# Four of eight first-pass blocks turned by VectorE squares and a DRAM round trip instead of TensorE

### What does this kernel compute?

```python
t_eff = jnp.clip(t[0], 1e-08, None)
x_spec = jnp.einsum('nk,nc->kc', evecs, x)
coefs = jnp.exp(-evals * t_eff)[:, None]
out = jnp.einsum('nk,kc->nc', evecs, coefs * x_spec)
return _layernorm(x + out, axis=-1)
```

### What does the change do?

Blocks 0 to 3 of the first pass (`MOVED`) are no longer turned by TensorE. VectorE transposes each of the four PSUM banks in squares of 32 x 32 into `x_raw` (two banks ahead of unit 50, two ahead of unit 51). GpSimd's DMA queue writes each block of 256 KB to the DRAM tensor `spectra` and reads it back in four transfers, so that spectrum rows lie on partitions. GpSimd multiplies by `coef` into `y_full`, ScalarE rounds it to `y_hi` and VectorE takes the rest to `y_lo`, block b ahead of its unit 61 + b. The rows of the second pass's matrix and the entries of `evals` are reordered on the host to the order of rows that this gives. `x_turned` goes to `x_raw` too, so its four loads move from units 60 to 63 to units 70, 86, 102 and 118. Blocks 4 to 15 are turned by TensorE as before.

```diff
+MOVED = 4
+Q = 32
...
+        def turns(b):
+
+            return b - MOVED + 1
+
+        def squares_due(u):
+
+            return [b for b in range(MOVED) if HEAD + SPLIT - 1 + b // 2 == u]
+
+        def moved_due(u):
+
+            return [b for b in range(MOVED) if PHASE - SPLIT + b == u]
+
+        def spec(b):
+
+            return x_raw[:, b * W:(b + 1) * W]
+
         def due(u, lag):
 
-            return [b for b in range(2 * BLOCKS) if turned_after(b) + lag == u]
+            return [b for b in range(MOVED, 2 * BLOCKS) if turned_after(b) + lag == u]
...
             def load_x_turned(n):
 
-                sp.wait_ge(x_lo_ready, len(X_ENDS) - 1)
+                sp.wait_ge(y_full_ready, MOVED)
                 part = slice(n * N // X_PARTS, (n + 1) * N // X_PARTS)
                 sp.dma_start(x_raw[:, part], x_turned[:, part]).then_inc(x_turned_loaded, 16)
...
-                if u >= PHASE - T and u < PHASE - T + X_PARTS:
-                    load_x_turned(u - PHASE + T)
+                if u >= PHASE + RAW and (u - PHASE - RAW) % (2 * PER_BLOCK) == 0 and u < PHASE + RAW + X_PARTS * 2 * PER_BLOCK:
+                    load_x_turned((u - PHASE - RAW) // (2 * PER_BLOCK))
...
             def take_sums(b):
 
                 act.wait_ge(lo_used, last_unit(b) + 1)
-                if b >= 2:
-                    act.wait_ge(turned, b - 1)
+                if b >= MOVED + 2:
+                    act.wait_ge(turned, turns(b - 2))
                 nc.scalar.activation(sums[:, b % 2], ps_acc[:, bank(b)], ACT.Copy).then_inc(sums_ready, 1)
 
+            def round_moved_y(b):
+
+                act.wait_ge(y_full_ready, b + 1)
+                nc.scalar.activation(y_hi[:, b * W:(b + 1) * W], y_full[:, b % 2], ACT.Copy).then_inc(moved_hi_ready, 1)
+
             def round_y(b):
 
-                act.wait_ge(turned, b + 1)
+                act.wait_ge(turned, turns(b))
...
+                for b in moved_due(u):
+                    round_moved_y(b)
...
+            def write_squares(b):
+
+                pool.wait_ge(squares_ready, b + 1)
+                nc.gpsimd.dma_start(spectra[b], spec(b)).then_inc(spectra_written[b % 2], 16)
+
+            def read_rows(b):
+
+                pool.wait_ge(spectra_written[b % 2], 16 * (b // 2 + 1))
+                by_quarter = spectra[b].rearrange("(q k) (a e) -> a k q e", k=Q, e=C)
+                for a in range(T):
+                    nc.gpsimd.dma_start(spec(b)[a * Q:(a + 1) * Q].rearrange("k (q e) -> k q e", e=C), by_quarter[a])\
+                        .then_inc(spec_loaded[b % 2], 16)
+
+            def scale_rows(b):
+
+                pool.wait_ge(spec_loaded[b % 2], 16 * T * (b // 2 + 1))
+                if b == 0:
+                    pool.wait_ge(coef_ready, 1)
+                if b >= 2:
+                    pool.wait_ge(moved_lo_ready, b - 1)
+                by_tile = spec(b).rearrange("p (q m c) -> p m q c", m=T, c=Q)
+                for m in range(T):
+                    k = b * T + m
+                    y = nc.gpsimd.tensor_scalar(y_full[:, b % 2, m * C:(m + 1) * C].rearrange("p (q c) -> p q c", c=Q),
+                                                by_tile[:, m], coef[:, k:k + 1], None, ALU.mult)
+                y.then_inc(y_full_ready, 1)
+
+            write_squares(0)
+            write_squares(1)
+            for b in range(MOVED):
+                read_rows(b)
+                if b + 2 < MOVED:
+                    write_squares(b + 2)
+            for b in range(MOVED):
+                scale_rows(b)
...
+            def turn_squares(b):
+
+                dve.wait_ge(lo_used, HEAD)
+                if b == 0:
+                    dve.wait_ge(x_lo_ready, len(X_ENDS) - 1)
+                nc.vector.transpose(spec(b), ps_acc[:, b]).then_inc(squares_ready, 1)
+
+            def low_moved_y(b):
+
+                dve.wait_ge(moved_hi_ready, b + 1)
+                part = slice(b * W, (b + 1) * W)
+                nc.vector.tensor_tensor(y_lo[:, part], y_full[:, b % 2], y_hi[:, part].bitcast(F32), ALU.subtract)\
+                    .then_inc(moved_lo_ready, 1)
+
             def low_y(b):
 
-                dve.wait_ge(y_hi_ready, b + 1)
+                dve.wait_ge(y_hi_ready, turns(b))
...
-                dve.wait_ge(turned, b - 1)
-                if g == 0:
-                    dve.wait_ge(x_turned_loaded, 16 * X_PARTS)
+                dve.wait_ge(turned, turns(b - 2))
+                if g % 2 == 0:
+                    dve.wait_ge(x_turned_loaded, 16 * (g // 2 + 1))
...
+                for b in squares_due(u):
+                    turn_squares(b)
                 for b in due(u, SPLIT - 1):
                     if b >= BLOCKS:
                         add_x(b - BLOCKS)
+                for b in moved_due(u):
+                    low_moved_y(b)
...
-                    pe.wait_ge(sums_ready, b + 1)
+                    pe.wait_ge(sums_ready, turns(b))
                 else:
                     pe.wait_ge(added, b - BLOCKS + 1)
-                if 1 <= b <= BLOCKS:
-                    pe.wait_ge(y_lo_ready, b)
+                if MOVED < b <= BLOCKS:
+                    pe.wait_ge(y_lo_ready, turns(b - 1))
...
-                elif q == 0 and b > WIDE:
-                    pe.wait_ge(sums_ready, b - 1 if b >= BLOCKS else 1)
+                elif q == 0 and b >= BLOCKS:
+                    pe.wait_ge(sums_ready, turns(b - 2))
+                elif q == 0 and b == BLOCKS - 1:
+                    pe.wait_ge(squares_ready, 1)
                 if u < HEAD:
                     pe.wait_ge(x_hi_ready, x_piece(head(u, T - 1)[0]) + 1)
-                if b == BLOCKS:
-                    pe.wait_ge(y_lo_ready, q + 1)
+                if b == BLOCKS and q < MOVED:
+                    pe.wait_ge(moved_lo_ready, q + 1)
+                elif b == BLOCKS:
+                    pe.wait_ge(y_lo_ready, turns(q))
...
+    order = np.arange(N).reshape(BLOCKS, T, T, Q)
+    order = np.concatenate([order[:MOVED].transpose(0, 2, 1, 3).ravel(), order[MOVED:].ravel()])
...
-        "a_rows": tiles(adj.T),
-        "evals": np.ascontiguousarray(evals.reshape(N // P, P).T),
+        "a_rows": tiles(adj.T[order]),
+        "evals": np.ascontiguousarray(evals[order].reshape(N // P, P).T),
...
+    spectra = nc.dram_tensor("spectra", (MOVED, P, W), F32).ap()
```

More of the change, by code:

```diff
@@ L32, with build @@
 X_PARTS = 4
+MOVED = 4
+Q = 32
 EPS = 1e-5
 T_MIN = 1e-8
-def build(nc, x, x_turned, a_wide, a_cols, a_rows, evals, t, out):
+def build(nc, x, x_turned, a_wide, a_cols, a_rows, evals, t, spectra, out):
     ctx = ExitStack()
@@ L59, in build @@
         part_sums = sb("part_sums", [P, HALF])
+        y_full = sb("y_full", [P, 2, W])
         ident = sb("ident", [P, P])
@@ L91, in build @@
         turned = sem("turned")
+        squares_ready = sem("squares_ready")
+        spectra_written = [sem(f"spectra_written{i}") for i in range(2)]
+        spec_loaded = [sem(f"spec_loaded{i}") for i in range(2)]
+        y_full_ready = sem("y_full_ready")
+        moved_hi_ready = sem("moved_hi_ready")
+        moved_lo_ready = sem("moved_lo_ready")
         y_hi_ready = sem("y_hi_ready")
@@ L397, in row_stats @@
             def row_stats(g):
-                dve.wait_ge(turned, BLOCKS + g + 1)
+                dve.wait_ge(turned, turns(BLOCKS + g))
                 if g >= 1:
@@ L447, in last_rows @@
                 add_first_half()
-                dve.wait_ge(turned, 2 * BLOCKS)
+                dve.wait_ge(turned, turns(2 * BLOCKS - 1))
                 dve.wait_ge(mean_ready, g)
@@ L628 @@
         args.append(nc.dram_tensor(f"in_{name}", a.shape, mybir.dt.from_np(a.dtype), kind="ExternalInput").ap())
+    spectra = nc.dram_tensor("spectra", (MOVED, P, W), F32).ap()
     result = nc.dram_tensor("out_0", (BLOCKS, P, T * C), F32, kind="ExternalOutput").ap()
-    build(nc, *args, result)
+    build(nc, *args, spectra, result)
     got = run_bass_kernel_spmd(nc, [arrays], core_ids=[0]).results[0]["out_0"]
```

### What did one profiled run look like?

The page is one execution under the profiler, slowest core; times in us unless marked ns, Lnnn a source line. Parts: engine busy times, 40 slices in busy tenths (PEclk is TensorE's granted clock), DMA queues, the critical chain, the costliest instruction groups (busy, mean ns, idle before and its releaser), DMA issues.

```text
span 371.3 us, 4382 instructions
## 1 busy us (share of the span) xinstructions
PE 362.8 (98%) x1628; PEld 299.4 (81%) x1628; DVE 331.7 (89%) x318; ACT 271.2 (73%) x223; POOL 0.7 (0%) x6
## 2 busy tenths in 40 slices
PE   7899999999999999999999999999999999999994
PEld 5688888878888888888888888888888888888884
DVE  3899889899889987999989998999989999998984
ACT  4887777788697777898977786766767766767741
POOL 0000000000000000000000000000000000000000
PEclk9899999999999999999999999999999999999999
DMA  7999999999999999999999999999999999999700
GB/s 236 413 411 409 423 419 410 423 422 420 421 422 420 422 420 420 413 379 423 423 421 395 420 360 372 425 341 426 379 407 385 358 418 342 430 387 394 304 26 28
DMA packets 23637, 140.82 MB, mean 379 GB/s; under 512 B 2880, under 2 KB 3392, under 8 KB 8768
## 3 DMA queue, kind: packets, MB, share of 16 engines
q1 hardware_dynamic: 23616, 140.54, 94.3%
HBM read 138.43 MB, written 2.10 MB: 378 GB/s over the span
## 4 chain that ended last, share of the span: by engine, by line
PE 96%; DMA 2%; SPq 1%; DVE 1%; ACT 0%; issue 0%; DVEq 0%
PE ps_acc L546 31%; PE ps_acc L549 31%; PE ps_acc L557 31%; PE ps_turn L501 2%; DMA raw<-in_a_wide 2%; PE ps_acc L508 1%; SPq L227 0%; ACT a_hi L255 0%; DVE stat L386 0%; SPq L197 0%; PE ps_acc L516 0%; DVE mean_var L435 0%; DVE rows L417 0%; DVE sums L382 0%; DVEq L39 0%
## 5 line engine op out<-in xcount | busy, mean ns | idle before, releaser
L342 DVE TENSOR_TENSOR a_lo<-raw,a_hi 128x2048 fp32r<-128x2048 f32 (+2 forms) x162 | 293.7, 1840 | 28.5 <-ACT a_hi L255 26.7
L255 ACT ACTIVATE a_hi<-raw 128x2048 fp32r<-128x2048 f32 (+2 forms) x162 | 250.1, 1559 | 71.1 <-PE ps_acc L549 40.6
L546 PE MATMUL ps_acc<-a_hi,x_hi 128*128 128x512 f32 x256 | 101.4, 396 | 2.7 <-ACT a_hi L255 2.7
L549 PE MATMUL ps_acc<-a_hi,x_lo 128*128 128x512 f32 x256 | 100.7, 393 | 0.0
L546 PE MATMUL ps_acc<-a_hi,y_hi 128*128 128x512 f32 x252 | 98.9, 392 | 0.0
L549 PE MATMUL ps_acc<-a_hi,y_lo 128*128 128x512 f32 x252 | 98.1, 389 | 0.0
L557 PE MATMUL ps_acc<-a_lo,x_hi 128*128 128x512 f32 x256 | 69.4, 391 | 0.0
L557 PE MATMUL ps_acc<-a_lo,y_hi 128*128 128x512 f32 x252 | 67.4, 389 | 0.0
L546 PEld LDWEIGHTS ps_acc<-a_hi,x_hi 128*128 128x128 f32 x256 | 48.4, 189 | 13.8 <-issue 2.8
L557 PEld LDWEIGHTS ps_acc<-a_lo,x_hi 128*128 128x128 f32 x256 | 48.3, 189 | 10.7 <-DVE a_lo L342 0.4
L549 PEld LDWEIGHTS ps_acc<-a_hi,x_lo 128*128 128x128 f32 x256 | 48.5, 190 | 9.9 <-DVE x_lo L334 0.2
(11 more groups left out here) (39 smaller groups left out, 42.3 us busy)
## 6 DMA issues: line engine op xcount, KB each, us to landing
raw<-in_a_rows SPq DMA_DIRECT2D x64, 1024.0 KB, 8.6
raw<-in_a_wide SPq DMA_DIRECT2D x36, 1024.0 KB, 12.1
raw<-in_a_cols SPq DMA_DIRECT2D x16, 1024.0 KB, 9.9
raw<-in_a_wide SPq DMA_DIRECT2D x22, 512.0 KB, 12.4
x_raw<-in_x_turned SPq DMA_DIRECT2D x4, 512.0 KB, 9.6
out<-rows SPq DMA_DIRECT2D x7, 256.0 KB, 8.1
raw<-in_a_wide SPq DMA_DIRECT2D x4, 256.0 KB, 3.3
x_raw<-in_x SPq DMA_DIRECT2D x2, 512.0 KB, 13.1
```

The lines of the kernel that those rows point to most:

```text
L255: nc.scalar.activation(a_hi[:, u % SPLIT, span(u, h)], raw[:, u % RAW, span(u, h)], ACT.Copy)\
L342: nc.vector.tensor_tensor(a_lo[:, u % SPLIT, span(u, h)], raw[:, u % RAW, span(u, h)], a_hi[:, u % SPLIT, span(u, h)].bitcast(F32), ALU.su ...
L546: nc.tensor.matmul(acc, side_hi[:, tile], part, start=k == 0, stop=False)
L549: mm = nc.tensor.matmul(acc, side_lo[:, tile], part, start=False, stop=False)
```

### How long did it take before?

| | before |
|---|---|
| time, median of 3 runs | 373.91 us (373.02 to 374.04) |
| time of the profiled execution | 373.1 us |
| span of the profiled execution | 371.3 us |
| TensorE (PE) busy | 362.8 us, 98% |
| VectorE (DVE) busy | 331.7 us, 89% |
| ScalarE (ACT) busy | 271.2 us, 73% |
| GpSimd (POOL) busy | 0.7 us |
| DMA moved | 140.82 MB, mean 379 GB/s |
| share of the chain that ended last | PE 96%, DMA 2% |

### Did it help?

The kernel now needs 1.6% more time.

The changed kernel takes 378.94 us (median of 6 runs, 378.41 to 380.15), the kernel before in the same comparison 373.58 us (373.02 to 374.78). The ratio is 1.0155, with a 95% interval of 1.014 to 1.017: slower by 5.4 us. The profiled execution has a span of 376.9 us against 371.3 us.

The account below looks back on a forecast made before the run. TensorE, busy 98% of the span, was taken to set the time. Four turns worth 1.95 us off 373.91 us give 371.95 us; with the round trip's timing open, it predicted 372.2 us, range 371.2 to 377.0.

Parts of the forecast that it names:

- The gain: On TensorE: four turns are removed, each costing 0.49 us, together worth 1.95 us.
- VectorE's lump of squares: On VectorE: squares taken in one lump of 2.4 us, absorbed by split parts kept three units of 2.72 us ahead.
- VectorE would have less to do in all: On VectorE: sixteen rests of 342 ns (5.5 us) go; four transposes and four subtractions, about 4.8 us, come.
- I expect it to be just enough: From unit 47's end to ScalarE's unit 61: about 27 us just suffice for twenty GpSimd transfers and the scaling.
- The other side: GpSimd's scaling: held up by VectorE's subtractions, sixteen multiplications take 29 us, giving about 377 us; chance of slower 0.30.
- The price of the stall: On TensorE: some 5 us of ScalarE's wait for `y_full` reach it once the spare units are used up.
- the DMA traffic was balanced against the turned `x` that leaves: DMA queues, 145 to 170 us: 2 MB more, 5 us at 403 GB/s, but 2 MB of turned x leave.

### Why was the prediction wrong?

**The main cause.** The kernel became 5.4 us slower (ratio 1.0155) mainly because the scaled rows of the moved blocks, `y_full`, reached ScalarE too late. GpSimd scaled only after all twenty transfers of the round trip, from 169.15 us on, and its 16 multiplications took 18.0 us. ScalarE, which makes the split parts in order, waited 3.3 us for block 2, and TensorE stood still for 2.77 us and then ran at half clock. With the whole change, but the scaling put between the transfers and four buffers instead of two, the kernel took 374.62 us against 372.91 us before: the same transfers and multiplications, and 3.7 of the 5.4 us are gone. With no round trip at all, but the scaling held back, it took 377.57 us against 373.08 us before. GpSimd started 2.3 us later there than in the changed kernel, but block 2 reached ScalarE at the same time (185.06 us against 185.18 us) and TensorE stood still for 2.57 us at the same place. A second cause shares in the delay: the round trip made the matrix's loads late. In the changed kernel GpSimd could start block 2 only when VectorE had freed a buffer, which hung on a load of 18.14 us, and this came 0.47 us after GpSimd was free itself.

**The gain: right in size, lost again.** The forecast was that four turns of TensorE are worth 1.95 us. In a kernel that left out the round trip and scaled early TensorE was 1.85 us ahead at the turn after unit 60 (177.03 us against 178.88 us). In the changed kernel, too, 1.93 us had come by the turn after unit 56, before the first wait. The kernel that left out the round trip lost its lead within the next four units, since block 2 could be scaled only when VectorE freed one of two buffers, and took 373.13 us, the time of the kernel before.

**VectorE's lump of squares: right.** It was forecast that VectorE could take four transposes near 0.6 us each without a stall. They came in two pairs with a subtraction between, of 1.31 us and 1.30 us, and TensorE did not wait in the changed kernel until 171 us. That VectorE would have less to do in all did not come: the four new subtractions took 0.68 to 0.77 us each, and it was busy for 332.4 us against 331.7 us.

**The step that failed: "I expect it to be just enough".** This was said of the round trip and the scaling together, for which there are about 27 us up to ScalarE's unit 61. The issue of the transfers alone took 26.4 us, from 142.71 to 169.12 us, because each read waits for its write (8.2 us to landing) and GpSimd issues in order. The scaling stood behind it in the same order and took 18.0 us more, up to 187.66 us: 45 us in all, where 27 us were there for the first block and some 35 us for the last, which is wanted three units later. No duration stood behind that step. The rows themselves were back in time: where ScalarE and VectorE scaled them, ScalarE never waited for one. What was missing is the sum of the two terms. With no transfers, a late start (170.82 us) and only a quarter of the multiplications the kernel took 373.12 us, and with no transfers, an early start and all of the multiplications 373.13 us, so neither term alone made the kernel slower than before.

**The other side: the mechanism was named, and came, but its size is partly luck.** It was said that GpSimd's multiplications might each be held up by VectorE's long subtractions, for about 377 us, but this was given as the less likely case. Each of the 16 waits was taken as 1.84 us, 29 us in all, where the multiplications took 18.0 us; the late start behind the transfers, the late loads and the clock, which are not in that sum, made up for it. In the trace a multiplication takes 592 ns at the least, 602 ns in the median and 2921 ns at most (the line that scales, in the changed kernel: min/median/max ns):

```profile
L385 POOL TENSOR_SCALAR y_full<-x_raw,coef x16: 592/602/2921, 169.2 to 187.1; 128x128 f32<-128x128 f32 x16
```

Two that were held, and VectorE's subtractions beside them, from the timeline (start us, us):

```profile
172.01 2.47 DVE L410 TENSOR_TENSOR a_lo<-raw,a_hi 128x2048 fp32r<-128x2048 f32 x1 [1.21 <-ACT a_hi L280]
172.55 2.40 POOL L385 TENSOR_SCALAR y_full<-x_raw,coef 128x128 f32<-128x128 f32 x1
...
182.30 2.37 DVE L410 TENSOR_TENSOR a_lo<-raw,a_hi 128x2048 fp32r<-128x2048 f32 x1
182.75 2.40 POOL L385 TENSOR_SCALAR y_full<-x_raw,coef 128x128 f32<-128x128 f32 x1
```

These two end 0.47 and 0.48 us after VectorE's subtraction (174.95 after 174.48, 185.15 after 184.67). So not every multiplication waits: four of the 16 took 2.40 us or more, and a block of four took 4.5 us on average (18.0 / 4) instead of 2.4 us. The section on who interferes with whom in the Trainium skill's page "SBUF — State Buffer" says that a VectorE instruction with two SBUF inputs contends with a GpSimd instruction that reads SBUF, and that the second one blocks until the first is done. The trace agrees, with 2.40 us for an instruction that takes 0.60 us alone. The same trace has VectorE instructions with one tensor in PSUM and one in SBUF, and a multiplication beside them was not held:

```profile
178.44 1.11 DVE L433 SCALAR_TENSOR_TENSOR y_lo<-ps_turn,coef,y_hi 128x128 fp32r<-128x128 f32 x4
...
178.69 1.18 POOL L385 TENSOR_SCALAR y_full<-x_raw,coef 128x128 f32<-128x128 f32 x2 [0.47 <-DVE y_lo L425]
```

But these are short (0.28 us each), and no run gave VectorE a long subtraction with one SBUF tensor, so the cause of the hold is read from the alignment and not isolated.

**Two terms that were left out.** The price of the stall was given as 5 us, with the clock left out. After 2.77 us of idleness TensorE's granted clock was 0.50 from 190 to 192 us, and eight matmuls took 3.51 us instead of 1.82 us. And the DMA traffic was balanced against the turned `x` that leaves, as if bytes alone counted. But the DMA engines moved less in that stretch: 368 and 309 GB/s from 150 to 160 and from 160 to 170 us, against 403 and 394 GB/s before. Loads of the first pass's last blocks landed after a median of 11.7 us instead of 9.9 us, and ScalarE waited 8.1 us for them. All four kernels with the round trip have a median of 11.6 to 11.9 us, all four without it one of 9.3 to 9.9 us. With the traffic alone, and its rows unused, the kernel took 373.82 us (ratio 1.0016): nothing of the gain of the four turns was left. With GpSimd's scaling left out and put on ScalarE and VectorE it took 376.06 us, so late loads and the extra work of these two together still cost 3 us over before. How that divides between them was not separated. 4.5 us for the lateness and 0.7 us for the traffic come near the measured 5.4 us, but they are not shares of it: each also hides 1.95 us of gain, and both draw on one lead of about three units.

### What carries over to other kernels?

Work that is moved off the bottleneck engine has to be timed as a chain with a deadline: add up each issue, each landing, each instruction of the slow engine and each wait for a buffer, and compare the end with the moment at which the in-order engine that feeds the bottleneck wants the result. Here 1.95 us were to be had, and one result that was 3.3 us late on ScalarE, when late loads had used up the lead, made them a loss of 5.4 us. Put the consumer's work between the transfers rather than behind them, and give it as many buffers as it has blocks (3.7 us here, the two together).

### What did the runs show of the hardware?

The chip showed three things that were not expected. A GpSimd multiplication of 128x128 takes 0.59 to 0.60 us when nothing holds it, and up to 2.92 us beside VectorE's subtractions; in the kernel that left out the round trip and scaled early, where VectorE had several back to back, up to 4.52 us. The busy share of the DMA engines hides what they lose: between 160 and 170 us the changed kernel moved 309 GB/s at a share of 1.01 (the first row), where the kernel before moved 394 GB/s at 1.00 (the second). That the round trip's small pieces (reads in runs of 512 bytes) do this was not isolated.

```profile
160.00:170.00 10.00, 10.00 (x48) 8.26 (x47) 6.42 (x5) 5.34 (x7) 5.19 (x9) 1.00 1.01 309
...
160.00:170.00 10.00, 10.00 (x49) 8.28 (x48) 9.69 (x11) 8.63 (x13) 0.00 (x0) 1.00 1.00 394
```

The third is TensorE's clock. Stalls of 1.05 us (no round trip, early scaling), of 1.93 us (scaling between the transfers) and of 2.44 us (scaling held back, no round trip) left the granted clock at 1.00, while the one of 2.77 us in the changed kernel and a second one of 2.57 us in the run with the scaling held back were followed by 0.50.
